# Folding two adapters into the partitions of each weight block

## The chip, the cores and the metric

One core of one Trainium2 chip runs the whole program. The metric is the device time of one execution in microseconds; lower is better. TensorE's granted clock has two levels here, 1.2 and 2.4 GHz; the profile gives it as a share of the higher one.

## The reference

```python
dW = einsum('i,ijk->jk', scale * wscale, wq.astype(f32)) + dot(scale, zp)   # wq: 32 adapters x 1024 x 1024 int32
W  = weight + dW                                                            # 1024 x 1024
b  = bias + einsum('i,ij->j', scale * bscale, bq) + dot(scale, zp)
out = x + einsum('bsi,oi->bso', x, W) + b                                   # x: 32 x 64 x 1024, 2048 tokens
```

The 32 integer matrices (134 MB) are summed with one coefficient each into one weight matrix; 2048 tokens are multiplied by it; the input is added again. Everything is float32. `x` and `out` are 8.4 MB each, `weight` is 4.2 MB.

## The kernel before

**Blocks.** The 1024 output rows are eight blocks of 128 rows, one row of a block in each partition. The first four blocks are taken as two *units* of two blocks (`PAIRED`, line 16): a partition holds two neighbouring rows, so a tile of one adapter is 128 x 2048 integers, 1 MB in runs of 8 KB. The last four blocks are units of one block: a tile holds two adapters of 128 x 1024, 1 MB in runs of 4 KB. The last block is cut into two halves of its columns (`pieces`, line 36); a tile there holds four adapters of 512 columns, in runs of 2 KB.

**Loads.** SyncE (lines 155 to 180) issues the four transfers of `x`, then the 128 tiles in order. The ring has five slots; from the sixth tile on each issue waits until VectorE has used the tile five places earlier (line 163). After the last tile come two stores (blocks 0 to 3, blocks 4 to 6), and then four stores of the last block, one for each quarter of the tokens. ScalarE's queue issues the small coefficient loads and the rows of `weight` (`load_weight`, line 336), which land in `W` itself.

**Sum.** GpSimd adds 1 on the diagonal of `W` (line 194), which gives the residual `x`. VectorE multiplies a tile by its coefficient and adds it to `W`: one instruction of 2048 columns for each tile of a pair (`sum_paired`, line 219); for a single block even adapters go into `W` and odd ones into `odd` (`sum_single`, line 240), which are added at the end (line 245).

**Product.** When a piece is whole, TensorE transposes it (`turn_w`, line 286, eight transposes for a block), ScalarE copies the result from PSUM and adds the zero-point sum (`take_w`, line 363), and TensorE multiplies: for each quarter `q` of the tokens 8 products of 128 x 512 (line 318), which the trace shows as two instructions each, 64 for a block. ScalarE adds the bias (line 379), TensorE turns the quarter back (`turn_back`, line 293), ScalarE copies it into `y` (line 384; for the last block VectorE, line 256). On TensorE the turn of the next piece stands behind the products of the present one and ahead of its last `turn_back`.

Of the kernel before, what the change touches and what calls it, by code (L numbers as in the profile page):

```python
# [11 lines left out]
P = 128  # L12
BANK = 512
RING = 5
X_TILE = 4
PAIRED = 2


def cond_linear_residual(nc: bass.Bass, x, scale, wq, wscale, bq, bscale, zp, weight, bias, out):
# [8 lines left out]
    assert Q == 4 and N % 4 == 0 and TT % X_TILE == 0 and NB > 2 * PAIRED + 2  # L28


    units = [(u * 2 * P, 2) for u in range(PAIRED)] + [(b * P, 1) for b in range(2 * PAIRED, NB)]
    LAST = len(units) - 1

    blocks = [(u, j) for u, (_, r) in enumerate(units) for j in range(r)]

    pieces = [(u, 0, IN) for u in range(LAST)] + [(LAST, 0, IN // 2), (LAST, IN // 2, IN // 2)]

    turns = [(g, n) for g, (u, _, _) in enumerate(pieces) for n, (v, _) in enumerate(blocks) if u == v]

    def per_tile(g):  # L40
        u, _, kc = pieces[g]
        return SLOT // (units[u][1] * kc)


    tiles = [(g, i0, per_tile(g)) for g in range(len(pieces)) for i0 in range(0, N, per_tile(g))]

    def alternates(g):

        return units[pieces[g][0]][1] == 1
# [4 lines left out]
    for g in range(len(pieces)):  # L54
        piece_begun.append(steps)
        for h, _, ni in tiles:
            if h == g:
                steps += ni
                tile_used.append(steps)
        steps += alternates(g)  # L60
        piece_whole.append(steps)
# [5 lines left out]
    with ctx:  # L67
# [9 lines left out]
        odd = sb("odd", [P, IN])  # L77
# [3 lines left out]
        ident = sb("ident", [P, P])  # L81
        scale_all = sb("scale_all", [P, N])
        wscale_all = sb("wscale_all", [P, N])
        zp_all = sb("zp_all", [P, N], I32)
        coef = sb("coef", [P, N])
        zp_terms = sb("zp_terms", [P, N])
# [12 lines left out]
        weight_loaded = [sem(f"weight_loaded{s}") for s in range(2)]  # L99
# [3 lines left out]
        ident_zeroed = sem("ident_zeroed")  # L103
        ident_ready = sem("ident_ready")
        resid_added = sem("resid_added")
        setup = sem("setup")
        b_rows_ready = sem("b_rows_ready")
# [20 lines left out]
        def row_block(u, j, width):  # L128

            row0, r = units[u]  # L130
            return slice(row0 + j, row0 + (P - 1) * r + j + 1, r)

        def y_bank(q, n):
            u, j = blocks[n]
            return y[:, q * QT:(q + 1) * QT, row_block(u, j, OUT)]
# [4 lines left out]
        def tile_view(t):  # L140

            g, _, ni = tiles[t]
            u, _, kc = pieces[g]
            return ring[:, t % RING, 0:ni * units[u][1] * kc].rearrange("p (i k) -> p i k", i=ni)

        def w_part(g):
            u, k0, kc = pieces[g]
            return W[:, u % 2, k0:k0 + units[u][1] * kc]

        def unit_rows(rows, u):  # L150
            row0, r = units[u]
            return rows[row0:row0 + r * P, :].rearrange("(p r) k -> p (r k)", r=r)

        @block.sync
        def _(sp):
            for i in range(TT // X_TILE):
                sp.dma_start(y[:, i * X_TILE:(i + 1) * X_TILE, :], x_rows[:, i * X_TILE:(i + 1) * X_TILE, :]  # L157
                             ).then_inc(x_loaded[i], 16)
            for t, (g, i0, ni) in enumerate(tiles):
                u, k0, kc = pieces[g]  # L160
                row0, r = units[u]
                if t >= RING:
                    sp.wait_ge(summed, tile_used[t - RING])
                if r == 1:
                    src = wq[i0:i0 + ni, row0:row0 + P, k0:k0 + kc].rearrange("i p k -> p i k")
                else:
                    src = wq[i0:i0 + ni, row0:row0 + r * P, :].rearrange("i (p r) k -> p i (r k)", r=r)
                sp.dma_start(tile_view(t), src).then_inc(tile_loaded[t % RING], 16)  # L168

            def store(n0, n1):  # L170

                sp.wait_ge(banks_free, n1 * Q)
                sp.dma_start(out_rows[:, :, n0 * P:n1 * P], y[:, :, n0 * P:n1 * P]).then_inc(stored, 16)

            store(0, 2 * PAIRED)
            store(2 * PAIRED, NB - 1)
# [3 lines left out]
            sp.wait_ge(stored, 16 * (2 + Q))  # L180

        @block.gpsimd
        def _(pool):
            nc.gpsimd.memset(ident[:, :], 0.0).then_inc(ident_zeroed, 1)
            pool.wait_ge(ident_zeroed, 1)
            nc.gpsimd.affine_select(out=ident[:, :], in_=ident[:, :], compare_op=ALU.not_equal, fill=1.0,
                                    base=0, pattern=[[-1, P]], channel_multiplier=1).then_inc(ident_ready, 1)
            pool.wait_ge(ident_ready, 1)
            for u, (row0, r) in enumerate(units):
                pool.wait_ge(weight_loaded[u % 2], 16 * (u // 2 + 1))  # L190
                for j in range(r):
                    cols = row_block(u, j, IN)
                    diag = W[:, u % 2, j * IN + cols.start:j * IN + cols.stop:r]
                    nc.gpsimd.tensor_tensor(diag, diag, ident[:, :], ALU.add).then_inc(resid_added, 1)  # L194

        @block.vector
        def _(dve):
            dve.wait_ge(coefs_loaded, 3 * 16)
            nc.vector.tensor_tensor(coef[:, :], scale_all[:, :], wscale_all[:, :], ALU.mult).then_inc(setup, 1)  # L199
            nc.vector.tensor_tensor(zp_terms[:, :], scale_all[:, :], zp_all[:, :], ALU.mult).then_inc(setup, 1)  # L200
            dve.wait_ge(setup, 2)
            nc.vector.reduce_sum(zp_sum[:, :], zp_terms[:, :], axis=AX.X).then_inc(setup, 1)

# [3 lines left out]
            dve.wait_ge(setup, 4)  # L207
# [3 lines left out]
            def sum_paired(g):  # L211

                step = piece_begun[g]
                for t, (h, i0, _) in enumerate(tiles):
                    if h != g:
                        continue
                    dve.wait_ge(tile_loaded[t % RING], 16 * (t // RING + 1))
                    dve.wait_ge(summed, step)
                    nc.vector.scalar_tensor_tensor(  # L219
                        out=w_part(g), in0=tile_view(t)[:, 0, :], scalar=coef[:, i0:i0 + 1], in1=w_part(g),  # L220
                        op0=ALU.mult, op1=ALU.add).then_inc(summed, 1)
                    step += 1

            def sum_single(g):

                kc = pieces[g][2]
                step = piece_begun[g]
                for t, (h, i0, ni) in enumerate(tiles):
                    if h != g:
                        continue  # L230
                    dve.wait_ge(tile_loaded[t % RING], 16 * (t // RING + 1))
                    for i in range(i0, i0 + ni):
                        ints = tile_view(t)[:, i - i0, :]
# [4 lines left out]
                        else:  # L238
                            to = odd[:, 0:kc] if i % 2 else w_part(g)
                            nc.vector.scalar_tensor_tensor(  # L240
                                out=to, in0=ints, scalar=coef[:, i:i + 1], in1=to,
# [3 lines left out]
                nc.vector.tensor_tensor(w_part(g), w_part(g), odd[:, 0:kc], ALU.add).then_inc(summed, 1)  # L245

            for g, (u, _, _) in enumerate(pieces):
                dve.wait_ge(resid_added, sum(r for _, r in units[:u + 1]))
                if alternates(g):
                    sum_single(g)  # L250
                else:
                    sum_paired(g)
# [6 lines left out]
        def _(pe):  # L259
# [12 lines left out]
            for n, (u, j) in enumerate(blocks):  # L272
                mm = nc.tensor.matmul(acc[:, 0, n:n + 1], b_rows[:, row_block(u, j, OUT)], b_coef[:, :],
                                      start=True, stop=True)
            mm.then_inc(b_done, 1)
            pe.wait_ge(xT_ready, TT)

            def turn_w(m):
                g, n = turns[m]
                u, k0, kc = pieces[g]  # L280
                j = blocks[n][1]
                pe.wait_ge(summed, piece_whole[g])
                if m >= 2:
                    pe.wait_ge(WT_ready, m - 1)
                for k in range(k0 // P, (k0 + kc) // P):
                    mm = nc.tensor.transpose(turn[:, m % 2, k * P:(k + 1) * P],  # L286
                                             W[:, u % 2, j * IN + k * P:j * IN + (k + 1) * P], ident[:, :])
# [9 lines left out]
            def turn_next(m):  # L297

                g, n = turns[m]
                if m + 1 < len(turns) and turns[m + 1][0] != g:  # L300
                    for m1 in range(m + 1, len(turns)):
                        if turns[m1][0] == g + 1:
                            turn_w(m1)

            for m in range(len(turns)):
                if turns[m][0] == 0:
                    turn_w(m)
            for m, (g, n) in enumerate(turns):
                u, k0, kc = pieces[g]
                first, last = k0 == 0, k0 + kc == IN  # L310
                pe.wait_ge(WT_ready, m + 1)
                if m == 0:
                    pe.wait_ge(b_taken, 1)
                for q in range(Q):
                    if first and n:
                        pe.wait_ge(banks_free, (n - 1) * Q + q + 1)
                    for k in range(k0 // P, (k0 + kc) // P):
                        mm = nc.tensor.matmul(acc[:, q, :], WT[:, m % 2, k, :], xT[:, k, q * BANK:(q + 1) * BANK],  # L318
# [5 lines left out]
                turn_next(m)  # L324
# [4 lines left out]
        def _(act):  # L329
# [6 lines left out]
            def load_weight(u):  # L336
                act.dma_start(W[:, u % 2, 0:units[u][1] * IN], unit_rows(weight, u)).then_inc(weight_loaded[u % 2], 16)

# [8 lines left out]
            load_weight(0)  # L347
            load_weight(1)
# [8 lines left out]
            act.wait_ge(setup, 3)  # L357

            def take_w(m):
                g, n = turns[m]  # L360
                u, k0, kc = pieces[g]
# [68 lines left out]
```

## Time and profile before

| | |
|---|---|
| median of 3 runs | 394.87 us (394.34 to 395.92) |
| profiled execution | 395.76 us, span 394.0 us |
| DMA | 155.5 MB, mean 395 GB/s over the span |
| VectorE busy | 319.4 us (81%) |
| TensorE busy | 269.8 us (68%), mean granted clock 0.86 |
| ScalarE busy | 62.8 us (16%) |
| GpSimd busy | 8.0 us (2%) |

The span runs from the first to the last instruction; the rest of an execution's time lies around it (395.76 - 394.0 = 1.76 us). The shares of busy time are averages over stages that differ: loads of `x` up to about 30 us, paired blocks up to 195 us, single blocks up to 323 us, the last block and its products up to 394 us.

### The profile page before, as it was taken

To read this page: it belongs to the slowest core of one execution; us is meant where nothing else is said; L and a number is where in the kernel's file an instruction comes from. 1 tells how busy PE (TensorE), PEld (TensorE's weight loads), DVE (VectorE), ACT (ScalarE), POOL (GpSimd) and SP (SyncE) were. 2 spreads that over 40 slices of the span, in tenths; PEclk is the share of its full clock that TensorE was granted. 3 is DMA by queue.
4 is the path that set the end of the run, shared out by engine and by line. 5 is a ranking of instruction groups with operands and counts; after the bars stand their busy time and mean duration, and the time that the engine had idled before them with its cause. 6 is when DMAs were issued, how large, how long until landed. Compare 5 with 4: busy or idle time off the path is not lost.

```text
span 394.0 us, 2368 instructions
## 1 busy us (share of the span) xinstructions
PE 269.8 (68%) x848; PEld 139.2 (35%) x848; DVE 319.4 (81%) x239; ACT 62.8 (16%) x87; POOL 8.0 (2%) x14
## 2 busy tenths in 40 slices
PE   0991000000049999990299999999999959999796
PEld 0871000000034444440254444444454434444343
DVE  0014999999998999999989999999999999798602
ACT  1680000000011112110031121121121111111011
POOL 0002000000001000000000000000001000000000
PEclk9995555555559999996599999999999999999999
DMA  7999999999999999999999999999999999999993
GB/s 261 427 390 420 422 422 421 423 422 421 422 423 418 423 421 422 422 423 421 410 407 408 409 410 409 408 409 410 410 409 410 409 391 353 330 372 325 401 374 104
DMA packets 39037, 155.52 MB, mean 395 GB/s; under 512 B 2897, under 2 KB 6993, under 8 KB 30066
## 3 DMA queue, kind: packets, MB, share of 16 engines
q1 hardware_dynamic: 37536, 151.00, 96.3%
q10 hardware_dynamic: 1490, 4.38, 2.9%
q8 instruction: 6, 0.10, 0.1%
q14 instruction: 5, 0.04, 0.0%
HBM read 146.99 MB, written 8.39 MB: 394 GB/s over the span
## 4 chain that ended last, share of the span: by engine, by line
DMA 71%; DVE 22%; PE 5%; SPq 1%; issue 1%; ACT 0%; DVEq 0%; ACTq 0%
DMA ring<-_itok_Bx4096x_dram 71%; DVE W L219 11%; DVE W L240 5%; PE acc L318 4%; DVE odd L240 4%; DVE W L245 1%; DVE odd L236 1%; SPq L157 0%; PE acc L293 0%; SPq L168 0%; ACT yT L379 0%; ACT WT L363 0%; DVE y L256 0%; PE turn L286 0%; DVEq L234 0%
## 5 line engine op out<-in xcount | busy, mean ns | idle before, releaser
L318 PE MATMUL acc<-xT,WT 128*128 128x512 f32 x512 | 227.0, 599 | 3.3 <-ACT WT L363 3.3
L219 DVE SCALAR_TENSOR_TENSOR W<-ring,coef,W 128x2048 f32<-128x2048 int32 x64 | 150.5, 2351 | 16.0 <-POOL W L194 5.8
L318 PEld LDWEIGHTS acc<-xT,WT 128*128 128x128 f32 x512 | 96.5, 193 | 116.5 <-issue 112.1
L240 DVE SCALAR_TENSOR_TENSOR W<-ring,coef,W 128x1024 f32<-128x1024 int32 (+1 forms) x80 | 85.6, 1070 | 11.8 <-DMA ring<-_itok_Bx4096x_dram 8.8
L286 PE MATMUL turn<-ident,W 128*128 128x128 f32 x64 | 11.7, 350 | 105.3 <-DVE W L219 100.3
L240 DVE SCALAR_TENSOR_TENSOR odd<-ring,coef,odd 128x1024 f32<-128x1024 int32 (+1 forms) x75 | 79.8, 1064 | 0.0
L379 ACT ACTIVATE yT<-acc,b_col 128x512 f32<-128x512 f32 x32 | 22.0, 687 | 186.7 <-PE acc L318 186.7
L286 PEld LDWEIGHTS turn<-ident,W 128*128 128x128 f32 x64 | 10.1, 184 | 106.7 <-issue 83.2
L363 ACT ACTIVATE WT<-turn,zp_sum 128x1024 f32<-128x1024 f32 (+1 forms) x9 | 9.2, 1019 | 126.0 <-PE turn L286 126.0
L267 PE MATMUL turn<-ident,y 128*128 128x128 f32 x128 | 18.0, 299 | 11.0 <-DMA y<-in_x_dram 10.2
L293 PEld LDWEIGHTS acc<-ident,yT 128*128 128x128 f32 x128 | 15.8, 142 | 14.6 <-issue 12.7
L267 PEld LDWEIGHTS turn<-ident,y 128*128 128x128 f32 x128 | 15.7, 154 | 13.1 <-issue 10.6
L293 PE MATMUL acc<-ident,yT 128*128 128x128 f32 x128 | 19.6, 276 | 1.1 <-ACT yT L379 1.1
L352 ACT COPY xT<-turn 128x1024 f32<-128x1024 f32 x16 | 15.8, 1013 | 6.5 <-PE turn L267 6.3
L256 DVE COPY y<-acc 128x512 f32<-128x512 f32 x4 | 2.8, 691 | 17.4 <-PE acc L293 17.4
L384 ACT COPY y<-acc 128x512 f32<-128x512 f32 x28 | 16.4, 608 | 0.4 <-PE acc L293 0.4
L199 DVE TENSOR_TENSOR coef<-scale_all,wscale_all 128x32 f32<-128x32 f32 x1 | 0.2, 191 | 19.9 <-DMA zp_all<-in__lenS_dram 19.9
L194 POOL TENSOR_TENSOR W<-W,ident 128x128 f32<-128x128 f32 x8 | 7.3, 920 | 290.4 <-DMA W<-in_L_cond_weight_dram 290.4
L205 DVE MEMSET b_coef<- 1x1 f32 x1 | 0.1, 59 | 6.5 <-DMA WT<-in_L_cond_bias_dram 6.5
L245 DVE TENSOR_TENSOR W<-W,odd 128x1024 f32<-128x1024 f32 (+1 forms) x5 | 5.1, 1011 | 0.2
L236 DVE TENSOR_SCALAR odd<-ring,coef 128x1024 f32<-128x1024 int32 (+1 forms) x5 | 3.2, 639 | 0.0
L352 ACT ACT_TABLE_LOAD x1 | 1.3, 1283 | 6.5 <-issue 6.5
(13 smaller groups left out, 6.3 us busy)
## 6 DMA issues: line engine op xcount, KB each, us to landing
ring<-_itok_Bx4096x_dram SPq DMA_DIRECT2D x128, 1024.0 KB, 10.3
y<-in_x_dram SPq DMA_DIRECT2D x4, 2048.0 KB, 15.8
out_dram<-y SPq DMA_DIRECT2D x1, 4096.0 KB, 22.3
out_dram<-y SPq DMA_DIRECT2D x1, 3072.0 KB, 27.1
W<-in_L_cond_weight_dram ACTq DMA_DIRECT2D x2, 1024.0 KB, 29.5
W<-in_L_cond_weight_dram ACTq DMA_DIRECT2D x4, 512.0 KB, 7.7
out_dram<-y SPq DMA_DIRECT2D x4, 256.0 KB, 2.3
WT<-in_itok_Bx_dram ACTq DMA_DIRECT2D x1, 128.0 KB
```

The source lines that it names most:

```text
L194: nc.gpsimd.tensor_tensor(diag, diag, ident[:, :], ALU.add).then_inc(resid_added, 1)
L219: nc.vector.scalar_tensor_tensor(out=w_part(g), in0=tile_view(t)[:, 0, :], scalar=coef[:, i0:i0 + 1], in1=w_part(g), op0=ALU.mult, op1=ALU ...
L240: nc.vector.scalar_tensor_tensor(out=to, in0=ints, scalar=coef[:, i:i + 1], in1=to, op0=ALU.mult, op1=ALU.add).then_inc(summed, 1)
L245: nc.vector.tensor_tensor(w_part(g), w_part(g), odd[:, 0:kc], ALU.add).then_inc(summed, 1)
L267: mm = nc.tensor.transpose(turn[:, t % 2, k * P:(k + 1) * P], y[:, t, k * P:(k + 1) * P], ident[:, :])
L286: mm = nc.tensor.transpose(turn[:, m % 2, k * P:(k + 1) * P], W[:, u % 2, j * IN + k * P:j * IN + (k + 1) * P], ident[:, :])
L293: mm = nc.tensor.transpose(acc[:, q, t * P:(t + 1) * P], yT[:, q % 2, t * P:(t + 1) * P], ident[:, :])
L318: mm = nc.tensor.matmul(acc[:, q, :], WT[:, m % 2, k, :], xT[:, k, q * BANK:(q + 1) * BANK], start=(k == 0), stop=(k == KT - 1))
L352: nc.scalar.copy(xT[:, :, t * P:(t + 1) * P], turn[:, t % 2, :].rearrange("k (j p) -> k j p", p=P)).then_inc(xT_ready, 1)
L363: nc.scalar.activation(WT[:, m % 2, k0 // P:(k0 + kc) // P, :], turn[:, m % 2, k0:k0 + kc].rearrange("k (j p) -> k j p", p=P), ACT.Identit ...
L379: nc.scalar.activation(yT[:, q % 2, :], acc[:, q, :], ACT.Identity, bias=b_col[:, n:n + 1]).then_inc(yT_ready, 1)
L384: nc.scalar.copy(y_bank(q, n), as_bank(q)).then_inc(banks_free, 1)
```

## The change

Seven of the eight blocks (`FOLDED`) are now summed in one way. Partition 2r+a holds rows 2r and 2r+1 of the block, from adapter i + 16a: even partitions carry adapters 0 to 15, odd partitions adapters 16 to 31. A tile is still 1 MB in runs of 8 KB, but is loaded by two transfers of 64 partitions, one to the even and one to the odd ones. A block takes 16 tiles and 16 instructions of VectorE, with a coefficient column (`coef2`) that differs between even and odd partitions. Even and odd sums are added by TensorE: `turn_w` multiplies by a 128 x 64 matrix `fold` with two ones in each column, 16 products of 64 columns in place of 8 transposes, and `take_w` puts the rows in order while it copies.

The rows of `weight` go into a new tile `stage` instead of `W` (even partitions; the odd ones stay zero), loaded on SyncE's queue; GpSimd adds the diagonal there, and the first instruction of a block reads `stage`. GpSimd clears `stage` first, and SyncE waits for that ahead of its first transfer. The last block is cut at three quarters: 768 columns in tiles of two adapters, then 256 columns in tiles of eight. The first seven blocks are stored by one transfer. TensorE's and ScalarE's order of turns is otherwise as before.

```diff
-    pieces = [(u, 0, IN) for u in range(LAST)] + [(LAST, 0, IN // 2), (LAST, IN // 2, IN // 2)]
+    LAST_CUT = [(0, 3 * IN // 4, 2), (3 * IN // 4, IN // 4, 8)]
+    pieces = [(n, 0, IN) for n in range(FOLDED)] + [(FOLDED, k0, kc) for k0, kc, _ in LAST_CUT]
...
+            def load_folded(t):
+                g, i, _ = tiles[t]
+                for a in range(2):
+                    src = wq[i + a * HALF, g * P:(g + 1) * P, :].rearrange("(p r) k -> p (r k)", r=2)
+                    sp.dma_start(ring[a:P:2, t % RING, :], src).then_inc(tile_loaded[t % RING], 16)
...
+            sp.wait_ge(stage_zeroed, 1)
+            load_stage(0)
             for i in range(TT // X_TILE):
...
+                if g < FOLDED and i == RING + 1:
+                    sp.wait_ge(summed, piece_begun[g] + 1)
+                    load_stage(g + 1)
+            sp.wait_ge(banks_free, (NB - 1) * Q)
+            sp.dma_start(out_rows[:, :, 0:(NB - 1) * P], y[:, :, 0:(NB - 1) * P]).then_inc(stored, 16)
...
+            nc.gpsimd.memset(stage[:, :], 0.0).then_inc(stage_zeroed, 1)
             nc.gpsimd.memset(ident[:, :], 0.0)
...
                     nc.vector.scalar_tensor_tensor(
-                        out=w_part(g), in0=tile_view(t)[:, 0, :], scalar=coef[:, i0:i0 + 1], in1=w_part(g),
+                        out=part, in0=ring[:, t % RING, :], scalar=coef2[:, i:i + 1],
+                        in1=part if i else stage[:, :], op0=ALU.mult, op1=ALU.add)
...
+                    if n < FOLDED:
+                        for j in range(2):
+                            at = k * P + j * H
+                            mm = nc.tensor.matmul(turn[:, g % 2, at:at + H],
+                                                  W[:, n % 2, j * IN + k * P:j * IN + (k + 1) * P], fold[:, :],
+                                                  start=True, stop=True)
...
+                if n < FOLDED:
+                    turned = turn[:, g % 2, :].rearrange("k (j r c) -> k j c r", r=2, c=H)
+                    to = WT[:, g % 2, :, :].rearrange("k j (c r) -> k j c r", r=2)
```

## Rows read from the trace of the kernel before

**Rows 1.** The page's chain that ended last: shares by engine.
```profile
DMA 71%; DVE 22%; PE 5%; SPq 1%; issue 1%; ACT 0%; DVEq 0%; ACTq 0%
```

**Rows 2.** Windows by stage: us, busy time (x instructions) by engine, clock, DMA share, rate.
```profile
0.00:2.00 2.00, 0.00 (x0) 0.00 (x0) 0.00 (x0) 0.00 (x0) 0.70 (x6) 1.00 0.46 98
2.00:4.00 2.00, 0.00 (x0) 0.00 (x0) 0.00 (x0) 0.00 (x0) 0.00 (x0) 1.00 0.76 264
...
40.00:160.00 120.00, 45.56 (x123) 22.80 (x124) 112.30 (x49) 7.88 (x11) 1.66 (x1) 0.67 1.01 421
...
220.00:250.00 30.00, 29.66 (x83) 13.97 (x82) 29.29 (x25) 5.17 (x9) 0.00 (x0) 1.00 1.03 409
...
350.00:370.00 20.00, 19.30 (x53) 8.71 (x52) 18.49 (x28) 2.33 (x4) 0.00 (x0) 1.00 1.00 351
372.00:382.00 10.00, 9.44 (x22) 4.41 (x23) 0.27 (x1) 1.88 (x3) 0.00 (x0) 0.83 1.05 403
```

**Rows 3.** The chain in order of time, paired blocks: start, length, what.
```profile
51.69 2.36 DVE W L219
...
64.11 2.36 DVE W L219
...
104.23 2.36 DVE W L219
...
106.69 2.36 DVE W L219
```

**Rows 4.** VectorE's timeline: first sum of block 4, last addition of block 6.
```profile
194.71 1.28 DVE L240 SCALAR_TENSOR_TENSOR W<-ring,coef,W 128x1024 f32<-128x1024 int32 x1 [0.26 <-DMA ring<-_itok_Bx4096x_dram]
...
321.67 1.23 DVE L245 TENSOR_TENSOR W<-W,odd 128x1024 f32<-128x1024 f32 x1
```

**Rows 5.** GpSimd's timeline, start of the program.
```profile
0.27 0.10 POOL L417 MEMSET const-float32-1.0<- 128x1 f32 x1
...
0.73 0.20 POOL L184 MEMSET ident<- 128x128 f32 x1 [0.29 <-POOLq L417]
```

**Rows 6.** SyncE's queue, start of the program.
```profile
0.74 2.05 SPq L157 DMA_DIRECT2D y<-in_x_dram  x4
```

**Rows 7.** TensorE's timeline: turns and products, blocks 1, 2, 6 and 7.
```profile
176.76 0.60 PE L293 MATMUL acc<-ident,yT 128*128 128x128 f32 x4
194.50 3.68 PE L286 MATMUL turn<-ident,W 128*128 128x128 f32 x16 [17.14 <-DVE W L219]
...
322.95 1.09 PE L286 MATMUL turn<-ident,W 128*128 128x128 f32 x8 [3.42 <-DVE W L245]
...
325.25 14.00 PE L318 MATMUL acc<-xT,WT 128*128 128x512 f32 x32 [0.77 <-ACT WT L363]
...
354.13 0.60 PE L286 MATMUL turn<-ident,W 128*128 128x128 f32 x4
...
355.51 14.00 PE L318 MATMUL acc<-xT,WT 128*128 128x512 f32 x32 [0.22 <-ACT WT L363]
```

**Rows 8.** Windows about an idle stretch of TensorE; columns as in rows 2.
```profile
180.00:182.00 2.00, 0.00 (x0) 0.00 (x0) 2.00 (x1) 0.00 (x0) 0.00 (x0) 0.80 1.01 422
...
198.00:200.00 2.00, 2.00 (x9) 1.28 (x8) 1.93 (x3) 1.78 (x3) 0.00 (x0) 0.94 1.04 416
```

**Rows 9.** Groups by line and shape: busy us, mean ns, idle before and releaser.
```profile
L240 DVE SCALAR_TENSOR_TENSOR W<-ring,coef,W 128x1024 f32<-128x1024 int32 x48 | 61.8, 1287 | 7.9 <-DMA ring<-_itok_Bx4096x_dram 5.4
...
L240 DVE SCALAR_TENSOR_TENSOR W<-ring,coef,W 128x512 f32<-128x512 int32 x32 | 23.9, 746 | 3.9 <-DMA ring<-_itok_Bx4096x_dram 3.4
...
L363 ACT ACTIVATE WT<-turn,zp_sum 128x1024 f32<-128x1024 f32 x7 | 7.8, 1114 | 110.5 <-PE turn L286 110.5
...
L273 PE MATMUL acc<-b_coef,WT 33*128 33x1 f32 x16 | 2.0, 251 | 0.0
```

**Rows 10.** The chain at the end, in order of time.
```profile
372.56 8.70 PE acc L318 x16
...
389.10 0.70 ACT yT L379
```

More of the change, by code:

```diff
@@ L27, in cond_linear_residual @@
     SLOT = 2 * IN
[L28 to L34, printed above, removed]
-    pieces = [(u, 0, IN) for u in range(LAST)] + [(LAST, 0, IN // 2), (LAST, IN // 2, IN // 2)]
[L38 to L49, printed above, removed]
+    HALF = N // 2
+    FOLDED = NB - 1
+    LAST_CUT = [(0, 3 * IN // 4, 2), (3 * IN // 4, IN // 4, 8)]
+    assert Q == 4 and N % 16 == 0 and TT % X_TILE == 0 and NB > 2
+    pieces = [(n, 0, IN) for n in range(FOLDED)] + [(FOLDED, k0, kc) for k0, kc, _ in LAST_CUT]
+    tiles = [(g, i, 1) for g in range(FOLDED) for i in range(HALF)]
+    for c, (_, _, ni) in enumerate(LAST_CUT):
+        tiles += [(FOLDED + c, i0, ni) for i0 in range(0, N, ni)]
     piece_begun, piece_whole, tile_used = [], [], []
@@ L76, in cond_linear_residual @@
         W = sb("W", [P, 2, SLOT])
-        odd = sb("odd", [P, IN])
+        stage = sb("stage", [P, SLOT])
         WT = sb("WT", [P, 2, KT, P])
@@ L81, in cond_linear_residual @@
         ident = sb("ident", [P, P])
+        pick = sb("pick", [P, 2, H])
+        fold = sb("fold", [P, H])
+        half = sb("half", [P, 2])
         scale_all = sb("scale_all", [P, N])
@@ L186, in _ @@
+            nc.gpsimd.memset(pick[:, :, :], 0.0).then_inc(zeroed, 1)
+            pool.wait_ge(zeroed, 2)
             nc.gpsimd.affine_select(out=ident[:, :], in_=ident[:, :], compare_op=ALU.not_equal, fill=1.0,
                                     base=0, pattern=[[-1, P]], channel_multiplier=1).then_inc(ident_ready, 1)
+            for a in range(2):
+                nc.gpsimd.affine_select(out=pick[:, a, :], in_=pick[:, a, :], compare_op=ALU.not_equal, fill=1.0,
+                                        base=-a, pattern=[[-2, H]], channel_multiplier=1).then_inc(picked, 1)
@@ L188, in _ @@
+            pool.wait_ge(picked, 2)
             pool.wait_ge(ident_ready, 1)
[L189 to L194, printed above, removed]
+            for n in range(NB):
+                pool.wait_ge(stage_loaded, 16 * (n + 1))
+                if n < FOLDED:
+                    for j in range(2):
+                        at = j * IN + n * P + j
+                        diag = stage[:, at:at + 2 * H - 1:2]
+                        nc.gpsimd.tensor_tensor(diag, diag, pick[:, 0, :], ALU.add).then_inc(resid_added, 1)
+                else:
+                    diag = stage[:, n * P:(n + 1) * P]
+                    nc.gpsimd.tensor_tensor(diag, diag, ident[:, :], ALU.add).then_inc(resid_added, 2)
@@ L230, in sum_single @@
                         continue
[L231 removed]
+                    landed(t)
                     for i in range(i0, i0 + ni):
[L233 removed]
+                        ints = last_view(t)[:, i - i0, :]
                         dve.wait_ge(summed, max(step - 1, piece_begun[g]))
@@ L238, in sum_single @@
                         else:
-                            to = odd[:, 0:kc] if i % 2 else w_part(g)
+                            to = odd[:, 0:kc] if i % 2 else part
                             nc.vector.scalar_tensor_tensor(
-                                out=to, in0=ints, scalar=coef[:, i:i + 1], in1=to,
+                                out=to, in0=ints, scalar=coef[:, i:i + 1], in1=to if i else stage[:, k0:k0 + kc],
                                 op0=ALU.mult, op1=ALU.add).then_inc(summed, 1)
@@ L244, in sum_single @@
                 dve.wait_ge(summed, step)
[L245 to L250, printed above, removed]
+                nc.vector.tensor_tensor(part, part, odd[:, 0:kc], ALU.add).then_inc(summed, 1)
+            for g, (n, _, _) in enumerate(pieces):
+                dve.wait_ge(resid_added, 2 * (n + 1))
+                if n >= 2:
+                    dve.wait_ge(w_turned, n - 1)
+                if g < FOLDED:
+                    sum_folded(g)
                 else:
-                    sum_paired(g)
+                    sum_last(g)
             for q in range(Q):
@@ L271, in _ @@
             pe.wait_ge(b_rows_ready, 2)
-            for n, (u, j) in enumerate(blocks):
-                mm = nc.tensor.matmul(acc[:, 0, n:n + 1], b_rows[:, row_block(u, j, OUT)], b_coef[:, :],
+            for n in range(NB):
+                mm = nc.tensor.matmul(acc[:, 0, n:n + 1], b_rows[:, n * P:(n + 1) * P], b_coef[:, :],
                                       start=True, stop=True)
@@ L295, in turn_back @@
                 mm.then_inc(y_turned, 1)
[L297 to L309, printed above, removed]
+            turn_w(0)
+            pe.wait_ge(b_taken, 1)
+            for g, (n, k0, kc) in enumerate(pieces):
                 first, last = k0 == 0, k0 + kc == IN
-                pe.wait_ge(WT_ready, m + 1)
-                if m == 0:
-                    pe.wait_ge(b_taken, 1)
+                pe.wait_ge(WT_ready, g + 1)
                 for q in range(Q):
@@ L356, in _, with take_w @@
             act.wait_ge(b_taken, 1)
[L357 to L361, printed above, removed]
-                act.wait_ge(w_turned, m + 1)
-                nc.scalar.activation(WT[:, m % 2, k0 // P:(k0 + kc) // P, :],
-                                     turn[:, m % 2, k0:k0 + kc].rearrange("k (j p) -> k j p", p=P),
-                                     ACT.Identity, bias=zp_sum[:, 0:1]).then_inc(WT_ready, 1)
-                if k0 + kc == IN and (n + 1 == NB or blocks[n + 1][0] != u) and u + 2 <= LAST:
-                    load_weight(u + 2)
-            def take_next(m):
-                g, n = turns[m]
-                if m + 1 < len(turns) and turns[m + 1][0] != g:
-                    for m1 in range(m + 1, len(turns)):
-                        if turns[m1][0] == g + 1:
-                            take_w(m1)
+            act.wait_ge(setup, 6)
+            def take_w(g):
+                n, k0, kc = pieces[g]
+                act.wait_ge(w_turned, g + 1)
+                if n < FOLDED:
+                    turned = turn[:, g % 2, :].rearrange("k (j r c) -> k j c r", r=2, c=H)
+                    to = WT[:, g % 2, :, :].rearrange("k j (c r) -> k j c r", r=2)
+                else:
+                    turned = turn[:, g % 2, k0:k0 + kc].rearrange("k (j p) -> k j p", p=P)
+                    to = WT[:, g % 2, k0 // P:(k0 + kc) // P, :]
+                nc.scalar.activation(to, turned, ACT.Identity, bias=zp_sum[:, 0:1]).then_inc(WT_ready, 1)
             def take_product(q, n):
```

150 lines of the change are left out of this document (78 added, 72 removed).

## The prediction

> **What bounds the kernel now.** I read the chain that ended last first: 71% of it is ring transfers, 22% VectorE, 5% TensorE [rows 1]. An average over stages decides nothing, so the windows by stage come next. From 40 to 160 us the DMA share is 1.01 at 421 GB/s and VectorE is busy 112.3 of 120 us [rows 2]: the transfers are the limit, VectorE is close behind. The chain in order of time gives the beat of the paired stage: five tiles, one round of the ring, from 51.69 to 64.11, 2.48 us each, which is 1.049 MB at 422 GB/s; where VectorE runs without a wait, a tile takes 106.69 - 104.23 = 2.46 us [rows 3]. The single blocks run at 409 GB/s with the share still above 1, and the last block, in runs of 2 KB, at 351 [rows 2]: shorter runs, slower transfers.
>
> The end is another matter. TensorE starts block 6 the moment its sum is whole, at 322.95, and from there to 394.0 it rests only for a few short waits: block 6 until 354.13, the first half of block 7 until 369.5, a wait of 1.6 us for the last half's sum, then the last half [rows 7, 10]. So the time is: load-bound until block 6 is whole, then 71.05 us that are nearly all TensorE. I price both stretches.
>
> **Start.** SyncE's first transfer goes out at 0.74 us [rows 6]; now it waits for GpSimd to clear 2048 columns. A clear of 1 column took 0.10 us and one of 128 columns 0.20 us [rows 5], so about 0.83 ns a column, 1.8 us for 2048, from 0.73 on: an estimate of 2.6 us for the first issue, 1.9 us later. Nothing covers this, because the stream is the bound from there on. If the slow first microseconds belong to the start of the program and not of the stream, only the bytes of the first 2.6 us are lost: 98 GB/s x 2 us and 264 x 0.6 make 0.35 MB [rows 2], 0.8 us at 421 GB/s. Bounds 0.8 and 1.9; I take 1.9, as the ramp looks like that of a stream (98, 264, then rising). The small loads of ScalarE's queue now run ahead of `x`; that makes the biases earlier and moves nothing that is late.
>
> **Up to block 4.** The bytes that must have landed when the sum of block 4 begins are the same in both: `x`, 2.5 MB of `weight` rows (five half-MB stages; before, two units and a half), 65 tiles. In both the tiles have 8 KB runs. So this point moves by the start alone, if a pair of 64-partition transfers runs as fast as one of 128. No row shows such a transfer under load. The bounds: at best no difference (the DMA share is already 1.01, so nothing to gain); at worst the two transfers of a tile use the machine one half each, which doubles a tile's 2.48 us. I take the first, since the nearest rows, tiles with the same 8 KB runs, the same bytes and the same ring, show 421 to 422 GB/s; the second is a rival. The Trainium skill speaks against the change here: "SBUF — State Buffer", section "Door 1: The DMA port swizzle", says that a transfer's rate depends on which ports its partitions reach, and its section on issuing two DMAs to hit both halves says that two transfers on the halves of the partitions ran only 6% better than one. Even and odd partitions are spread over all ports, unlike halves, so the page alone doesn't decide it; no run here shows it.
>
> **Blocks 4 to 6.** Before: from 194.71 to 322.95, when TensorE takes block 6: 128.2 us [rows 4, 7]. After: three blocks of 16 MB tiles and half a MB of stage, 17.30 MB at 421 GB/s, 41.1 us each, 123.3 us; the end of the last sum falls on the same phase (one tile less to land, 2.49, one sum more, 2.46). Gain 4.9 us. VectorE doesn't take this back: 16 x 2.46 = 39.3 us a block, 1.8 us under the transfers, and the final addition of 1.23 us [rows 4] is gone; should the loads be freed, this 1.8 is all that could be gained per block. The stage load is issued after the seventh tile, its wait is for a sum long done, and the diagonal is added some 20 us before the block ends, so SyncE's queue and VectorE don't stall on it. SyncE has twice the issues, at about 0.5 us each (four in 2.05 [rows 6]): 1 us per 2.48 us tile, hidden.
>
> **The folded turn.** Eight transposes become 16 products of 64 columns, two instructions each, 32 in all. The trace has no such form. The products of one column, bound by their weight loads, took 2.0 us for 16 [rows 9], 0.125 each; transposes took 1.09/8 = 0.136 at the high clock and 3.68/16 = 0.23 at the low one [rows 7]. So 4.0 us at the high clock, 7.4 at the low. Which clock? A folded block keeps TensorE for about 36 us of 41, so it rests 5 us. TensorE's work on block 1 ended at 177.4 [rows 7], and between 180 and 182 the clock fell (mean 0.80 [rows 8]), so a rest of 5 us costs the clock. The turn at 194.50 ran at 0.23 a piece, the low level, and from 198 to 200 the clock was at 0.94 [rows 8]: back some 3.6 us after work began. I take 16 instructions at 0.23 and 16 at 0.125: 5.7 us, against 1.09 before; +4.6. Bounds +1.0 (one instruction each, 16 x 0.125 = 2.0 us) and +6.3. On six blocks this lies inside the 5 us of rest; on block 6 it is on the path.
>
> The copy of the turned block in ScalarE reads PSUM in two strands. The plain one took 1.11 us [rows 9]. Bounds 1.1 and 2.2; I take 1.1, as it moves the same elements.
>
> **The last block.** In the sum, 768 columns cost about 1.02 us (halfway between 0.746 and 1.287 [rows 9]), 0.06 less back to back: 32 of them and the final addition make some 33 us, and the transfers, between 351 and 409 GB/s for 12.6 MB [rows 2], 31 to 36 us. TensorE is with block 6 until 5.7 + 1.4 (copy) + 28.9 (325.25 to 354.13 [rows 7]) = 36.0 us after block 6 is whole. So the three quarters are there, or up to 0.5 us late, and TensorE goes on without a rest. Turn and copy of 768 columns: 1.38 us for 512 (354.13 to 355.51 [rows 7]), with half as much again of its two parts 1.9. Products 48 x 0.4375 = 21.0 (14.00 for 32 [rows 7]). By then the last quarter, in 1 KB runs that no row shows (four tiles; 351 GB/s makes 3.0 us each, half of it 6.0, so 12 to 24 us after the first part's 31 to 36, with 3 us of sum behind: 46 to 63 us), must be whole by 36.0 + 1.9 + 21.0 = 58.9. I take 50, near the 2 KB row: not on the path, and 4 us late at the far end. Turn and copy of the last quarter 0.9, its products and three turns back 28.9 - 21.0 = 7.9, and from the bias of the last quarter on, as before, 394.0 - 389.1 = 4.9 [rows 10]. Sum: 36.0 + 1.9 + 21.0 + 0.9 + 7.9 + 4.9 = 72.6 against 71.05: +1.5. In that sum two things are already gone: the 1.6 us wait for the last half, and the slow products after it (16 in 8.70 [rows 10] instead of 7.0). The larger cut buys these; the folded turn spends more.
>
> **The big store** waits for block 6's results, about 39 us after block 6 is whole, and in the queue for the last tiles; 7.3 MB at 403 GB/s [rows 2] is 18.2 us, so it lands at about 68 of 72.6. Hidden, with 4 us of cover; if the 1 KB runs are slow it ends last, at up to 4 us more, within the same lateness as above.
>
> **Sum.** 395.76 (profiled execution) + 1.9 - 4.9 + 1.5 = 394.3. That execution was 0.89 us above the median, so on the scale of the median 393.4. About half a per cent, 2 us, is what a measurement of this kernel can tell from no change.
>
> **Rivals.**
> *The two transfers of a tile get in each other's way.* Place: every load of the seven folded blocks. If pairs of transfers ran at half the rate, a block would take 82.2 us instead of 41.1, +288 us: 680 us. For it: a tile is cut in two with gaps between its partitions, and no row says that this is free. Against: nothing in the trace. It decides early: each per cent of rate lost costs 2.9 us, so 1.2% makes the kernel slower by over 0.5%. This is the mechanism that the page named above would give. I give 0.15 to a large loss (over 410 us, up to 680) and 0.17 to a small one (1.5 to 4.5%, from twice as many transfers with half the runs each: 397 to 406 us).
> *A longer tail.* The strided copy at 2.2, the turn at 7.4 and the last quarter late at once: +1.1, +1.7 and +1 us, 397. Chance 0.07.
> *A gentler start and turn.* The ramp absorbs the clear (-1.1), the turn stays at 4.0 (-1.7) or takes half as many instructions: 390.5. For it, the bounds above; 0.09.
> *Nothing of the 8 KB runs arrives*: if 409 GB/s came from something other than the runs, a single block stays at about 42.3 us, the 4.9 shrinks to 1.3, and 397 us follows; against it the paired stage, which changes rate with the tile's form. Counted with the small loss.
>
> **How the numbers follow.** Forecast 0.52, its own range 391 to 396, centre 393.4: 0.21 of it is under 392.9, 0.31 within 0.5%. Faster: 0.21 + 0.09 = 0.30. Slower (above 396.8): 0.15 + 0.17 + 0.04 of the longer tail = 0.36. The rest, 0.34, is within 0.5%. The range 390 to 406 holds the forecast, the gentle start, the tail and the small loss, about 0.83.
>
> **What would show it.** Right: 420 to 423 GB/s in every folded block at a DMA share of 1, a beat of 41 us between the first sums of two blocks, block 6 whole near 320 us, TensorE without a wait from there to the end. Wrong on the rate: a steady rate under 415 in the same windows, and VectorE waiting for the ring more than 0.1 us a tile. Wrong on the turn: the time from a block's last sum to its first product other than 7 us. Wrong on the tail: a wait of TensorE for the last quarter, or the big store landing last.

## The result: half a per cent slower

| | before | after |
|---|---|---|
| median of 14 runs | 394.83 us | 396.89 us |
| ratio, 95% interval | | 1.0047 (1.0028 to 1.0066) |
| profiled execution, span | 395.76 us, 394.0 us | 396.40 us, 394.6 us |
| DMA, mean over the span | 395 GB/s | 394 GB/s |
| VectorE busy | 319.4 us | 313.3 us |
| TensorE busy, granted clock | 269.8 us, 0.86 | 316.5 us, 0.859 |

I had forecast 393.4, a gain of 0.35%; it is a loss of 0.5%. The chain that ended last and two lines of the late transfers, from the page of the changed kernel; they answer to [rows 1]:

```profile
DMA 57%; DVE 19%; PE 17%; SPq 4%; issue 1%; ACT 1%; POOL 0%; DVEq 0%; ACTq 0%; POOLq 0%
...
out_dram<-y SPq DMA_DIRECT2D x1, 7168.0 KB, 27.7
...
ring<-_itok_Bx4096x_dram SPq DMA_DIRECT2D x4, 1024.0 KB, 17.2
```

TensorE's share of the chain went from 5 to 17%. The windows by stage of the changed kernel (columns as in [rows 2]) show where the transfers stand:

```profile
0.00:10.00 10.00, 0.00 (x0) 0.00 (x0) 1.28 (x7) 1.28 (x1) 3.58 (x12) 1.00 0.48 169
...
160.00:200.00 40.00, 36.99 (x108) 19.52 (x109) 36.61 (x17) 5.78 (x9) 1.52 (x2) 0.88 1.01 422
...
320.00:330.00 10.00, 9.65 (x39) 7.85 (x40) 9.93 (x11) 2.08 (x3) 0.00 (x0) 0.55 1.03 401
...
350.00:360.00 10.00, 9.45 (x37) 5.05 (x35) 4.94 (x10) 2.84 (x5) 0.00 (x0) 1.00 0.84 170
360.00:370.00 10.00, 10.00 (x24) 4.50 (x25) 6.51 (x16) 0.88 (x2) 0.00 (x0) 1.00 0.86 195
```

The folded stage runs at 422 GB/s, as fast as the paired blocks did: nothing is lost there. The three quarters of the last block, in 3 KB runs, go at 401, the last quarter, in 1 KB runs, at 170 to 195 with the DMA share under 0.9. VectorE's timeline has the first sums of block 4 and of block 7, which answer to [rows 4]:

```profile
197.06 2.35 DVE L246 SCALAR_TENSOR_TENSOR W<-ring,coef,stage 128x2048 f32<-128x2048 int32 x1 [0.31 <-DMA ring<-_itok_Bx4096x_dram]
...
320.06 1.02 DVE L268 SCALAR_TENSOR_TENSOR W<-ring,coef,stage 128x768 f32<-128x768 int32 x1
```

Blocks 4 to 6 take 123 us instead of 128.2, and block 6 is whole at 320.0 instead of 322.95. Up to here 3 us are won. That 320.0 falls so close to the 319.95 of my sum has luck in it: block 4 began 2.35 us later and not 1.9, and the three blocks took 122.9 us and not 123.3. Then TensorE's timeline, which answers to [rows 7]:

```profile
319.98 6.25 PE L320 MATMUL turn<-fold,W 128*128 128x64 f32 x32 [2.65 <-DVE W L246]
326.02 1.06 PE L331 MATMUL acc<-ident,yT 128*128 128x128 f32 x4
327.43 15.84 PE L344 MATMUL acc<-xT,WT 128*128 128x512 f32 x32 [0.35 <-ACT WT L391]
...
358.16 0.82 PE L324 MATMUL turn<-ident,W 128*128 128x128 f32 x6
...
359.97 20.87 PE L344 MATMUL acc<-xT,WT 128*128 128x512 f32 x48 [0.55 <-ACT WT L391]
```

and the clock about it, in windows of 2 us (clock third from the end):

```profile
318.00:320.00 2.00, 0.02 (x1) 0.02 (x1) 1.92 (x1) 0.00 (x0) 0.00 (x0) 1.00 1.03 402
320.00:322.00 2.00, 2.00 (x14) 2.00 (x14) 1.94 (x3) 0.00 (x0) 0.00 (x0) 0.73 1.04 404
322.00:324.00 2.00, 2.00 (x11) 2.00 (x11) 2.00 (x3) 0.00 (x0) 0.00 (x0) 0.50 1.02 398
...
328.00:330.00 2.00, 2.00 (x3) 0.67 (x2) 2.00 (x3) 0.34 (x1) 0.00 (x0) 0.50 1.03 402
330.00:332.00 2.00, 2.00 (x5) 0.85 (x4) 1.99 (x3) 0.00 (x0) 0.00 (x0) 0.71 1.03 399
```

The clock falls at about 321, a microsecond into the turn, and is back only at about 331. The 32 instructions of the turn run at 0.195 us each, the first 32 products take 15.84 us instead of 14.0. From block 6 whole to the turn of the last block it is 358.16 - 319.98 = 38.2 us; I had 36.0. From there to the end 36.4 us; I had 36.6.

### The profile page after: what moved, and what is told of

Read it like the earlier page. It is cut to its first block, busy times and chain, and to the rows that moved or that the text cites. A ratio compares the mean times of both kernels' runs of the same rounds, so it can differ in the third digit from the quotient of the medians.

```text
span 394.6 us, 2801 instructions
## 1 busy us (share of the span) xinstructions
PE 316.5 (80%) x1016; PEld 176.9 (45%) x1016; DVE 313.3 (79%) x192; ACT 61.9 (16%) x87; POOL 14.1 (4%) x25
## 4 chain that ended last, share of the span: by engine, by line
DMA 57%; DVE 19%; PE 17%; SPq 4%; issue 1%; ACT 1%; POOL 0%; DVEq 0%; ACTq 0%; POOLq 0%
DMA ring<-_itok_Bx4096x_dram 57%; DVE W L246 19%; PE acc L344 15%; SPq L144 3%; PE turn L320 2%; PE acc L331 1%; ACT WT L391 1%; SPq L162 1%; POOL stage L186 0%; PE turn L324 0%; ACT yT L395 0%; DVE y L287 0%; SPq L155 0%; DVEq L245 0%; DVEq L236 0%
## 5 line engine op out<-in xcount | busy, mean ns | idle before, releaser
L246 DVE SCALAR_TENSOR_TENSOR W<-ring,coef,W 128x2048 f32<-128x2048 int32 x105 | 246.9, 2351 | 23.3 <-DMA ring<-_itok_Bx4096x_dram 11.8
L344 PE MATMUL acc<-xT,WT 128*128 128x512 f32 x512 | 238.7, 624 | 4.6 <-ACT WT L391 4.6
L344 PEld LDWEIGHTS acc<-xT,WT 128*128 128x128 f32 x512 | 100.7, 201 | 126.7 <-issue 120.6
L320 PE MATMUL turn<-fold,W 128*128 128x64 f32 x224 | 43.3, 383 | 54.3 <-DVE W L246 54.3
L320 PEld LDWEIGHTS turn<-fold,W 128*128 128x128 f32 x224 | 42.0, 293 | 55.8 <-issue 39.0
L246 DVE SCALAR_TENSOR_TENSOR W<-ring,coef,stage 128x2048 f32<-128x2048 int32 x7 | 16.5, 2352 | 18.8 <-DMA ring<-_itok_Bx4096x_dram 18.8
L268 DVE SCALAR_TENSOR_TENSOR W<-ring,coef,W 128x768 f32<-128x768 int32 (+1 forms) x30 | 22.5, 749 | 8.6 <-DMA ring<-_itok_Bx4096x_dram 8.5
L391 ACT ACTIVATE WT<-turn,zp_sum 128x1024 f32<-128x1024 f32 (+2 forms) x9 | 9.2, 1020 | 116.6 <-PE turn L320 96.0
L268 DVE SCALAR_TENSOR_TENSOR stage<-ring,coef,stage 128x768 f32<-128x768 int32 (+1 forms) x30 | 22.4, 746 | 0.0
L204 POOL TENSOR_TENSOR stage<-stage,pick 128x64 f32<-128x64 f32 x14 | 9.9, 725 | 242.0 <-DMA stage<-in_L_cond_weight_dram 242.0
```

Source lines behind the costliest of these rows:

```text
L204: nc.gpsimd.tensor_tensor(diag, diag, pick[:, 0, :], ALU.add).then_inc(resid_added, 1)
L246: nc.vector.scalar_tensor_tensor(out=part, in0=ring[:, t % RING, :], scalar=coef2[:, i:i + 1], in1=part if i else stage[:, :], op0=ALU.mul ...
L268: nc.vector.scalar_tensor_tensor(out=to, in0=ints, scalar=coef[:, i:i + 1], in1=to if i else stage[:, k0:k0 + kc], op0=ALU.mult, op1=ALU.a ...
L320: mm = nc.tensor.matmul(turn[:, g % 2, at:at + H], W[:, n % 2, j * IN + k * P:j * IN + (k + 1) * P], fold[:, :], start=True, stop=True)
L344: mm = nc.tensor.matmul(acc[:, q, :], WT[:, g % 2, k, :], xT[:, k, q * BANK:(q + 1) * BANK], start=(k == 0), stop=(k == KT - 1))
L391: nc.scalar.activation(to, turned, ACT.Identity, bias=zp_sum[:, 0:1]).then_inc(WT_ready, 1)
```

## The experiments

Theory: the end of the kernel is TensorE's chain, and the folded turn, entered after a rest, keeps the clock low until well into the products behind it. Rivals: the rest alone does it, whatever the turn looks like; or the 1 KB runs and the store queued behind them set the end; or the late start does. All ratios are to the kernel before, on the same chip.

**The kernel before, once more.** 

> The kernel before once more, for a second trace of it. Its times fall into two groups, about 394.2 and 395.8 us. Theory: the upper group is the executions in which TensorE's clock falls in the short wait ahead of the last half of block 7 (16 products in 8.70 us in the trace already read, at 7.0 at full clock). It expects that a trace of the lower group (span about 392.4) shows those 16 products in about 7.0 us and the clock at 1.00 between 372 and 376. Rival: the groups differ elsewhere, in the start or in the transfers; then the end takes the same time in both.

Its span was 392.7 us, one of the lower group. TensorE's timeline of that execution:

```profile
322.76 1.97 PE L286 MATMUL turn<-ident,W 128*128 128x128 f32 x8 [2.81 <-DVE W L245]
324.52 1.06 PE L293 MATMUL acc<-ident,yT 128*128 128x128 f32 x4
325.93 15.41 PE L318 MATMUL acc<-xT,WT 128*128 128x512 f32 x32 [0.35 <-ACT WT L363]
...
372.82 7.13 PE L318 MATMUL acc<-xT,WT 128*128 128x512 f32 x16 [0.78 <-ACT WT L363]
```

As expected, the 16 products take 7.13 us and not 8.70. But block 6 lost its clock here (15.41 for 32), in the place where the first trace kept it, and that after a rest of 2.81 us, where the first trace had one of 3.42 [rows 7]: the length of the rest alone doesn't decide. The wait for the last half is gone, because TensorE comes later: block 6 took 33.5 us up to the turn of block 7 and not 31.2, and still the products of the last half begin at 372.82, in the first trace at 372.56. So a slow block 6 cost the kernel before next to nothing at the end; the changed kernel has no such wait to lose it in. The execution on which I had summed was one of the dearer ones, and the slow products that I let the change remove are not in every execution.

**Filling the rest.** 

> The changed kernel, with three products of 512 columns into an unused half of the turn buffer put in TensorE's rest ahead of each folded turn (2.6 us; the rest there is 2.7 to 2.8 us). Theory A, the folded turn itself cannot hold or lift the clock: the clock still falls in the turn or just behind it, and the products of block 6 still begin slowly (32 in over 15 us); no gain, within 0.5 us of the changed kernel. Theory B, the rest of 2.7 us drops the clock and the form of the turn does not matter: the clock stays at 1.00, the turn of block 6 takes 4.0 to 4.5 us instead of 6.26 and the 32 products behind it 14.0 instead of 15.84, so 3.5 to 4 us are gained.

```diff
+                if g + 1 < FOLDED:
+                    for _ in range(3):
+                        nc.tensor.matmul(turn[:, (g + 1) % 2, 0:BANK], WT[:, g % 2, 0, :], xT[:, 0, 0:BANK], start=True, stop=True)
                 if g + 1 < len(pieces):
                     turn_w(g + 1)
```

398.19 us, ratio 1.0078 (1.0054 to 1.0102): no gain, by the ratios some 1.2 us more than the changed kernel, though the intervals overlap. The timeline tells why, with blocks 5 and 6 under each other:

```profile
280.87 3.68 PE L320 MATMUL turn<-fold,W 128*128 128x64 f32 x32
284.39 0.61 PE L331 MATMUL acc<-ident,yT 128*128 128x128 f32 x4
285.76 14.00 PE L344 MATMUL acc<-xT,WT 128*128 128x512 f32 x32 [0.76 <-ACT WT L395]
...
321.37 7.09 PE L320 MATMUL turn<-fold,W 128*128 128x64 f32 x32 [3.98 <-DVE W L246]
328.25 1.06 PE L331 MATMUL acc<-ident,yT 128*128 128x128 f32 x4
329.67 16.02 PE L344 MATMUL acc<-xT,WT 128*128 128x512 f32 x32 [0.35 <-ACT WT L395]
```

Without a rest ahead of it (block 5) the folded turn runs at 0.115 us an instruction and the clock stays up. But a block that keeps its clock is done sooner, the next rest is longer than the fill (3.98 us left), and block 6 is slow again, its turn wholly so. The whole trace alternates like this: blocks 1, 3 and 5 without a rest and at the high clock, blocks 2, 4 and 6 with rests of 3.2 to 4.0 us and slow. The time settles nothing; the trace speaks for the rest as what lets the clock fall, though not by its length alone.

**A wider turn.** 

> The changed kernel, with the folded turn in products of 128 columns instead of 64: two for each 128 columns of W, summed in PSUM, rows already in order (the copy is then plain). As many instructions and weight loads, twice the columns. Theory A (64-column products neither hold nor lift the clock): the clock comes back during the turn or within 2 us behind it, 32 products of block 6 in 14.0 to 14.5 us instead of 15.84; 1.5 to 2.5 us faster than the changed kernel. Theory B (only the rest ahead of the turn counts): the clock stays low as long as before, same time within 0.5 us, or slower by as much as the wider products take.

```diff
-                            mm = nc.tensor.matmul(turn[:, g % 2, at:at + H], W[...], fold[:, :], start=True, stop=True)
+                            mm = nc.tensor.matmul(turn[:, g % 2, k * P:(k + 1) * P], W[...], fold[:, j, :],
+                                                  start=(j == 0), stop=(j == 1))
```

```profile
320.94 5.47 PE L328 MATMUL turn<-fold,W 128*128 128x128 f32 x32 [5.13 <-DVE W L255]
326.25 0.60 PE L339 MATMUL acc<-ident,yT 128*128 128x128 f32 x4
327.61 14.00 PE L352 MATMUL acc<-xT,WT 128*128 128x512 f32 x32 [0.77 <-ACT WT L394]
...
356.50 0.82 PE L332 MATMUL turn<-ident,W 128*128 128x128 f32 x6
```

```profile
320.00:322.00 2.00, 1.06 (x6) 1.06 (x7) 1.87 (x3) 0.00 (x0) 0.00 (x0) 0.81 1.03 401
...
324.00:326.00 2.00, 2.00 (x17) 2.00 (x16) 2.00 (x3) 0.00 (x0) 0.00 (x0) 0.84 1.02 398
```

As theory A has it: the clock falls just behind the rest (of 5.13 us now), but comes back inside the turn (0.84 from 324 to 326, 1.00 from 326 on), and the 32 products take 14.00 us. Block 6 needs 356.50 - 320.94 = 35.6 us, 2.6 less. Yet the time falls by much less than the 1.5 to 2.5 us expected: 396.19 us, 1.0028 (1.0014 to 1.0042). In this trace block 6 was whole 1 us later than in the changed kernel's, so TensorE and VectorE are done 1.7 us earlier, at 390.2 instead of 391.9. The span ends at 394.6 in both: the last stores take 4.2 us to land instead of 2.4, as this kernel's transfers show.

```profile
out_dram<-y SPq DMA_DIRECT2D x1, 7168.0 KB, 29.5
...
out_dram<-y SPq DMA_DIRECT2D x4, 256.0 KB, 4.2
```

**x first.** 

> The changed kernel, with the four loads of x issued first and the wait for the clear and the first stage load behind them. If the wait of 1.9 us at the start counts in full, 1.9 us faster than the changed kernel, with block 6 whole at 318 instead of 320 us. If the slow first microseconds belong to the start of the program and absorb it, less than 0.8 us.

```diff
-            sp.wait_ge(stage_zeroed, 1)
-            load_stage(0)
             for i in range(TT // X_TILE):
                 sp.dma_start(y[:, ...], x_rows[:, ...]).then_inc(x_loaded[i], 16)
+            sp.wait_ge(stage_zeroed, 1)
+            load_stage(0)
```

394.40 us, 0.9975 (0.9956 to 0.9994), against 1.0047 of the changed kernel some 2.8 us, more than the 1.9 expected. Block 6 is whole at 318.04, 1.9 us earlier than in the changed kernel's trace; in the traces of the fill, the wide turn, the cut, and wide turn with cut, which start like the changed kernel, it was whole at 320.9 to 321.4, and in the three other traces with x first, further down, at 317.9 to 318.2. So the start costs 1.8 to 3.5 us, by the execution. In the traced execution, by chance the fastest (span 391.2, 392.99 us; most others stand at 394.4), the rest ahead of block 6 was 1.18 us, and the narrow turn kept its clock: 3.79 us, then 14.00.

**The cut.** 

> The changed kernel, with the last block cut in two halves of 512 columns (tiles of four adapters, runs of 2 KB) instead of three quarters and a quarter (runs of 1 KB, which the trace of the changed kernel shows at some 175 GB/s). Theory TensorE (the chain of TensorE sets the end, with its slow clock behind the folded turn of block 6): the same time within 0.6 us, as TensorE has the same columns to do; only the big store lands some 8 us earlier. Theory transfers (the 1 KB runs and the store queued behind them set the end): 1.5 us or more are gained.

```diff
-    LAST_CUT = [(0, 3 * IN // 4, 2), (3 * IN // 4, IN // 4, 8)]
+    LAST_CUT = [(0, IN // 2, 4), (IN // 2, IN // 2, 4)]
```

397.80 us, 1.0062 (1.0038 to 1.0086): no gain over the changed kernel. The big store landed 22.6 us after its issue at 361.9, 384.5 instead of 388.6, 4 us earlier and not 8. The span is 396.0 us and not 394.6, but block 6 was whole at 321.42; from there to the end of VectorE's last copy it is 71.85 us, in the changed kernel 71.87. So earlier transfers change nothing while the narrow turn stands: TensorE alone sets the end here.

**Wider turn and cut together.** 

> The changed kernel, with both the folded turn in products of 128 columns and the last block cut in halves. The wide turn alone shortened TensorE's stretch for block 6 by 2.6 us in the trace but the time by only 0.7. If the late transfers (1 KB runs, then the big store) took the rest, the time now falls by 2 to 2.6 us against the changed kernel, to about 394.5 us. If the gain went elsewhere, it stays near 396.2.

395.55 us, 1.0006 (0.9985 to 1.0027). Beside the cut alone, on the same chip, this is 2.25 us for the wider turn, where beside the changed kernel it had shown 0.7. So the late transfers did hide much of the rest. Against the changed kernel it is some 1.6 us by the ratios; I had expected 2 to 2.6.

**All three.** 

> The changed kernel, with the wide turn, the last block in halves, and x loaded ahead of the clear and the first stage load. If the three causes (clock, late transfers, late start) are separate and complete, their gains add: 2 to 2.6 and 1.5 to 1.9, so 392.2 to 393.2 us, faster than the kernel before by 0.4 to 0.7%. If they hide one another, not under 394.

392.64 us, 0.9921 (0.9892 to 0.9951), as expected: about 0.8% under the kernel before and 1.3% under the changed one. Start and turn add up: 2.25 us (wider turn, beside the cut alone) and 2.9 us (x first, beside the two others).

**Halves of the partitions.** 

> The changed kernel, with the two adapters of a tile in partitions 0 to 63 and 64 to 127 instead of even and odd ones; the same bytes, runs and numbers of transfers. If what matters is which ports one transfer reaches, each transfer now has half of them: by the Trainium skill's page SBUF — State Buffer (section on two DMAs to hit both halves) the folded stage would drop towards 210 GB/s and the time rise to some 600 us or more. If the queue lets the two halves run side by side, the rate stays at 420 and the time within 2 us of the changed kernel.

```diff
-                    sp.dma_start(ring[a:P:2, t % RING, :], src)
+                    sp.dma_start(ring[a * H:(a + 1) * H, t % RING, :], src)
```

(`stage`, `pick` and with it `fold` and `coef2` follow.) 648.41 us, in one execution. The same stretch of the folded stage as above, in this kernel's windows:

```profile
160.00:200.00 40.00, 9.33 (x38) 8.38 (x39) 21.16 (x9) 2.08 (x3) 0.00 (x0) 0.50 1.02 227
```

Half the rate, at a full DMA share. So the rival that I feared is real, and the even and odd partitions are what avoids it. The Trainium skill's "SBUF — State Buffer", section "Door 1: The DMA port swizzle", has a transfer's rate follow from the ports that its partitions reach, and 64 neighbouring partitions at about half of the full rate; this run agrees, with 227 GB/s against 422. The section "Can I just issue two DMAs to hit both halves?" of the same page of the Trainium skill has two transfers on the two halves run hardly faster than one; that the pair here stays at 227 agrees too, though no run has one such transfer alone.

**All three, and the rest filled.** 

> The kernel with wide turn, halves and x first, with five products of 512 columns (4.3 us) put in TensorE's rest of some 5 us ahead of each folded turn. If the rest is what drops the clock, it stays up through block 6: the turn there takes 4.2 to 4.5 us instead of 5.7, 1.2 to 1.5 us gained (about 391.3). If the products push the turn back or the rest left still drops the clock, no gain within 0.5 us.

With five products in each rest, 391.46 us, 0.9889 (0.9857 to 0.9922), on the point estimates the fastest, though its interval overlaps that of the three alone. In its trace the fill again left a rest of 2.64 us ahead of block 6 and the turn took 5.47 us; in block 5, with 1.18 us left, 3.84. So block 6 didn't become what was expected, and what the fill is worth stays open.

**x first and the cut, narrow turn.** 

> The changed kernel with x first and the last block in halves, the folded turn left as it is (64 columns). If the narrow turn's slow clock has a price of its own once start and transfers are mended, 1.5 to 2.5 us slower than with the wide turn, in about 394.5 us, with single executions as fast as the wide one where the clock happens to stay up. If it has none, 392.6.

394.49 us, 0.9967 (0.9940 to 0.9993), single executions from 390.96 to 395.70. With the wide turn 0.9921, and from 391.63 to 393.18: the wide turn is worth about 1.8 us by the ratios, and narrows the spread. The trace here has the clock low throughout the turn and 16.02 us for the 32 products; in the trace of all three, with the wide turn, it is 14.00:

```profile
317.87 7.09 PE L320 MATMUL turn<-fold,W 128*128 128x64 f32 x32 [4.35 <-DVE W L246]
...
326.16 16.02 PE L344 MATMUL acc<-xT,WT 128*128 128x512 f32 x32 [0.35 <-ACT WT L391]
```

```profile
317.99 5.72 PE L328 MATMUL turn<-fold,W 128*128 128x128 f32 x32 [5.05 <-DVE W L255]
...
324.92 14.00 PE L352 MATMUL acc<-xT,WT 128*128 128x512 f32 x32 [0.77 <-ACT WT L394]
```

So the narrow turn has its price with the start and the transfers mended too.

## Why the prediction was wrong

**Right: the transfers.** "I take the first": the pair of 64-partition transfers ran at 421 to 422 GB/s. The rivals of a large and a small loss, 0.32 together, fall; the halves show that the large one was a danger in earnest.

**Right: blocks 4 to 6.** 123.3 us forecast, 123 measured; block 6 whole at 320.0, which the sum had at 322.95 + 1.9 - 4.9 = 319.95. Other traces with the same late start have block 6 whole at 320.9 to 321.4, so that close a match is the execution's.

**Right in the trace, short in general: the start.** 1.9 us taken, the upper of two bounds. In the profiled execution it was that (319.98 against 318.04 with x first); other executions paid up to 3.5. The first issue stands at 2.56 us, as estimated. The bound was too low: I had let the stream start later, but not slower. From 0 to 10 us the changed kernel moves 169 GB/s and the kernel with x first 261; the other four traces with the late start move 138 to 147, which by an estimate at 421 GB/s is 2.7 to 2.9 us of stream lost. Why some executions start slower is open.

**The step that failed: the folded turn.** "Which clock? ... back some 3.6 us after work began ... 16 instructions at 0.23 and 16 at 0.125: 5.7 us." The row behind it was of transposes of 128 columns, and I took its return of the clock for a turn of another form. The measured turn is 6.25 us, which is near by luck: I had the clock low from the first instruction and high from the middle on, and it was high for the first microsecond and low from there. The clock isn't back at its end, and the products that I had counted at full clock, 28.9 us, took 30.7. Block 6 takes 2.2 us more than I had, which turns the tail's +1.5 into +3.6. The wide turn, with the same 32 instructions, has the clock back before its end; that shows it, and not in block 6 alone. In the changed kernel's trace the clock is back 11.2 to 11.7 us after the start of each of the seven folded turns, in that of the wide turn after 3.7 to 4.4, and all the first 32 products there take 14.0 us. The rest was mis-sized too: I had 5 us a block, and as the block keeps TensorE longer it was 2.65 ahead of block 6, with a fall of the clock all the same.

**A second failure: the scale.** I subtracted 0.89 us from the sum since the profiled execution of before was that much above its median. But what made it dear was the slow 16 products, 1.7 us, which my sum had just removed as part of the change. The second trace of before doesn't have them. By the profiled executions the change cost 0.64 us, by the medians 2.06; the 1.4 between are the 0.9 by which before's profiled execution stood above its median and the 0.5 by which after's stood below its own. What the dearer executions of the changed kernel (397.3 to 397.8 us, six of 14) pay for, no trace shows.

**The rival that came near in the number.** "A longer tail", at 397 us and a chance of 0.07, is close to the measured 396.89, but not by its terms: the strided copy took 1.11 us and not 2.2, the turn 6.25 and not 7.4, and the last quarter was not late.

**The last quarter and the store: no wait, but no cover either.** The four tiles of 1 KB runs were summed 6 us apart, the far end of what I allowed; the sum was whole at 376.0, 56 us after block 6, not 50, and 4.7 us before TensorE asked. The big store landed at 388.6, 68.6 us after block 6, as I had it (68). What I left out are the four last stores behind it in the same queue. In the changed kernel they still land in 2.4 us (2.3 before), but with TensorE done 1.7 us earlier they take 4.2. So the transfers end close behind TensorE, and the wide turn alone could show only 0.7 us of its 2.6.

## What to carry to other kernels

A chain of TensorE that is entered after a rest is priced with the clock that its own first instructions bring back: take a row of the same form, and if there is none, let the bounds include a low clock right through the work that follows. Before a term is scaled to the median, look whether the profiled execution's excess lies in the very instructions that the change touches; a second trace of the kernel before would have shown it. And where two chains end within a microsecond or two of each other, mending either alone shows little or nothing: count every transfer in the queue, down to the last small store.

## What the runs showed of the hardware

- Two transfers on 64 partitions each: 421 to 422 GB/s where they take even and odd partitions, 223 to 228 where they take the two halves. Everything else was equal.
- The length of the runs in the loads: 8 KB 422 GB/s, 4 KB 409, 3 KB about 400, 2 KB about 350, and 1 KB only 170 to 195 at a DMA share of 0.84 to 0.86. The last step is far larger than the ones before. The tiles of these runs gather one adapter (8 KB, in each transfer), two (4 KB and 3 KB), four (2 KB) and eight (1 KB), so what is the runs' length and what the number of places isn't told apart for the short ones.
- A turn of 32 instructions of 64 columns, entered after rests of 2.65 and 3.98 us, ran at the low clock to its end, and the clock was back only in the products behind it. So it was in every trace with this turn wherever the clock had fallen: back 8.7 to 14.0 us after the turn's start, and 14.9 to 16.7 us for the 32 products. With 128 columns the clock was back 3.7 to 5.8 us after the start, before the turn's end, and the 32 products took 14.0 us, in every folded block of four traces. What it is about the columns that makes the difference stays open.
- A rest alone doesn't tell whether the clock falls. Entered after rests of 0, 0.7 and 1.18 us the narrow turn kept the high clock; ahead of block 6 of the kernel before, the clock stayed up over 3.42 us in one trace and fell in 2.81 us in the other.
